# Narrow attention: ScalarE's copies ahead of its exponentials, last rows of the rotary matrices by transfers, gathers in another step of the loop

**Trace summary.** How to read it: one execution, slowest core, us unless ns; L and a number is a source line. 1 busy time by engine, 2 the same in 40 slices (tenths; PEclk the granted TensorE clock), 3 DMA queues, 4 the chain that set the end, 5 groups by cost and what they waited for, 6 DMA issues and landing times. The chain is left out here.

```text
span 1649.1 us, 44211 instructions
## 1 busy us (share of the span) xinstructions
PE 1381.9 (84%) x15744; PEld 1100.1 (67%) x15744; DVE 1138.1 (69%) x4095; ACT 798.6 (48%) x1969; POOL 743.5 (45%) x1085
## 2 busy tenths in 40 slices
PE   1688888847999997968999999999854787866998
PEld 0466666735666665946778777778643666656998
DVE  5567766478888754658887878877545666656777
ACT  1355554634555543415565556565432665543332
POOL 3776774145444311136666666666436444230000
PEclk9899999867999997979999999999975999967999
DMA  4423331036555410010000000000005444200000
GB/s 124 124 79 89 100 89 36 2 114 180 153 159 166 147 39 1 1 39 2 2 1 2 2 2 2 2 1 2 2 7 137 131 128 129 60 1 4 17 16 16
DMA packets 79768, 95.17 MB, mean 58 GB/s; under 512 B 11281, under 2 KB 70993, under 8 KB 74200
## 3 DMA queue, kind: packets, MB, share of 16 engines
q1 hardware_dynamic: 72488, 90.13, 18.9%
q10 hardware_dynamic: 7088, 2.51, 0.6%
HBM read 70.10 MB, written 21.00 MB: 55 GB/s over the span
## 5 line engine op out<-in xcount | busy, mean ns | idle before, releaser
L1233 POOL TENSOR_TENSOR rot_qk<-rot_turns 128x512 f32<-128x512 f32 x128 | 163.8, 1280 | 160.9 <-DVE rot_turns L1354 157.9
L602 ACT ACTIVATE cross_expT<-cross_scoreB 128x512 f32<-128x512 f32 x256 | 151.5, 600 | 131.6 <-PE cross_scoreB L792 117.9
L723 DVE CUSTOM_DVE_ANT_0 self_seen<-self_scoreA,v_causal 128x128 bf16<-128x128 f32 x512 | 113.5, 281 | 79.4 <-PE self_scoreA L792 79.4
L1271 ACT COPY rot_pT<-rot_turn 128x512 f32<-128x512 f32 x128 | 81.8, 639 | 161.5 <-PE rot_out L1432 156.3
L1224 POOL TENSOR_TENSOR rot_probs<-rot_probs,rot_inv 128x512 f32<-128x512 f32 x128 | 132.9, 1040 | 24.7 <-DVE rot_inv L1317 22.5
L1251 ACT ACTIVATE rot_probs<-rot_score,rot_negmax 128x128 f32<-128x128 f32 x512 | 142.1, 435 | 0.0
L723 DVE CUSTOM_DVE_ANT_0 cross_seen<-cross_scoreA,cross_mask_q 128x128 bf16<-128x128 f32 x512 | 117.4, 286 | 34.6 <-PE cross_scoreA L792 34.6
L716 DVE TENSOR_REDUCE cross_negmax<-cross_scoreA 128x4 f32<-128x512 f32 x128 | 87.5, 688 | 73.1 <-PE cross_scoreA L792 71.3
L1354 DVE TENSOR_TENSOR rot_turns<-rot_proj,v_rope_cos 128x512 f32<-128x512 f32 x128 | 87.8, 686 | 56.0 <-PE rot_proj L1007 55.9
L792 PE MATMUL cross_scoreA<-cross_ks,cross_qs 125*128 125x128 bf16 x1024 | 104.5, 228 | 21.3 <-DMA cross_ks<-mask_scratch 8.3
L505 POOL TENSOR_SCALAR_AFFINE_SELECT self_expT<-self_expT 128x512 f32<-128x512 f32 x128 | 80.4, 634 | 70.9 <-ACT self_expT L602 70.0
(11 more groups left out here) (306 smaller groups left out, 4007.5 us busy)
## 6 DMA issues: line engine op xcount, KB each, us to landing
stack_scratch<-cross_part SPq DMA_DIRECT2D x32, 384.0 KB, 2.6
cross_qs<-stack_scratch SPq DMA_DIRECT2D x64, 192.0 KB
cross_ks<-stack_scratch SPq DMA_DIRECT2D x64, 192.0 KB
stack_scratch<-self_part SPq DMA_DIRECT2D x16, 384.0 KB
self_qs<-stack_scratch SPq DMA_DIRECT2D x32, 192.0 KB
self_ks<-stack_scratch SPq DMA_DIRECT2D x32, 192.0 KB
v_w_up<-in_L_ffn_up_weights SPq DMA_DIRECT2D x9, 512.0 KB, 6.7
v_w_down<-in_L_ffn_down_weights SPq DMA_DIRECT2D x9, 512.0 KB, 7.5
```

Source lines behind the costliest of these rows:

```text
L602: act.activation(expT[:, j % 4, :], scoreB[j % 2][:], ACT.Exp).then_inc(exp_done, 1)
L723: dve.tensor_tensor_reduce(seen[:, (8 * k + u) % 3, i, :], scoreA[u % 2][:, i * S:(i + 1) * S], hidden, -1.0, 3e38, ALU.add, ALU.min, to[: ...
L1233: pool.tensor_tensor(qk[:, n % 2, u % 2, u // 2], turns[:, i % 2, 0], turns[:, i % 2, 1, ::-1, :], ALU.add).then_inc(rotated, 1)
L1271: act.copy(pT[:, un % 2, :], turnb[:]).then_inc(pT_ready, 1)
```

**Old kernel.**

| what | value |
|---|---|
| time, median of 3 | 1645.86 us (1645.46 to 1646.17) |
| profiled execution: its own time, its span | 1650.84 us, 1649.1 us |
| busy: TensorE / VectorE / ScalarE / GpSimd | 1381.9 / 1138.1 / 798.6 / 743.5 us |
| self-attention, 180 to 220 us: TensorE / VectorE / ScalarE / GpSimd busy | 34.90 / 28.41 / 22.65 / 29.18 us of 40 |
| first cross-attention, 540 to 580 us | 38.20 / 30.73 / 21.95 / 14.22 us of 40 |
| its last full steps, 580 to 620 us | 39.75 / 21.84 / 18.85 / 4.09 us of 40 |
| second cross-attention, 1320 to 1360 us | 32.99 / 26.15 / 25.20 / 17.82 us of 40 |
| TensorE passes into `lateb` from `less_last`, w_up | x8, median 594 ns, 585.0 to 624.3 us |
| granted clock, share of full | 1.00 in all four stretches |
| SyncE's gathers into `self_qs` | 192.0 KB each, two large ones a pair |

**Computes.**

```python
x = x + attn0(ln(x))            # self-attention, 16 heads of 8, causal: narrow_attention "self"
x = x + xattn0(ln(x), ctx)      # cross-attention with a full mask:      narrow_attention "cross0"
x = x + ffn0(ln(x))             # expand, butterfly, gelu, butterfly, contract
x = x + attn1(ln(x))            # rotary attention: q = x @ wq.T + bq, the same for k and v, 16 heads of 64
x = x + xattn1(ln(x), ctx)      # cross-attention with a row mask:       narrow_attention "cross1"
x = x + experts(ln(x))          # shared part and top 2 of 8 experts
```

**Modification.** ScalarE does `copy_out` and `copy_onT` ahead of the exponential of their slot. In self-attention the transfer of the maxima rows is issued by SyncE (`max_rows`), between its gathers of queries and keys and at the end of the step, and no longer by ScalarE. In the second cross-attention SyncE's loop gathers pair `t - 1` after writing it in step `t`, where it gathered pair `t - 2` at the start of the step. The rotary matrices get the last row taken off by GpSimd, from a copy of it that a transfer spreads over all partitions, and their last row is then overwritten by the bias with another transfer; ScalarE and VectorE split them from SBUF, two steps earlier for the last of them.

```diff
@@ SyncE
+            def max_rows(n, b):
+                sp.wait_ge(front_emptied, filled(f"max{b}", n))
+                sp.dma_start(qs[MAXROW:MAXROW + 3, n % LANES, :, b * S:(b + 1) * S], mT[:, n % 2, b, :]).then_inc(
+                    m_rows[b][n % 2], 16)
...
+                if kind == "cross1":
+                    if has(t - 1):
+                        write_parts(t - 1)
+                else:
+                    if has(t - 2):
+                        lane_free(t - 2)
+                        stack_queries(t - 2, (t - 2) % LANES)
+                    if own and has(t - 4):
+                        max_rows(t - 4, 1)
+                    if has(t - 2):
+                        stack_keys(t - 2, (t - 2) % LANES)
+                    if has(t - 1):
+                        write_parts(t - 1)
                 if cross and t and has(t + 1):
...
                     load_ctx(t + 1)
+                if kind == "cross1":
+                    if has(t - 1):
+                        lane_free(t - 1)
+                        stack_queries(t - 1, (t - 1) % LANES)
+                        stack_keys(t - 1, (t - 1) % LANES)
...
+                if own and has(t - 3):
+                    max_rows(t - 3, 0)
...
-                    if t == NP:
+                    if t == NP + 1:
...
                             sp.dma_start(whole_weights(v, i), a[name]).then_inc(late_loaded[i], 16)
                             for half in range(2):
-                                sp.dma_start(bias_half(v, i, half), a["L1_attn_b" + name[1]][:, half * 512:(half + 1) * 512]
-                                             ).then_inc(late_loaded[i], 16)
+                                sp.dma_start(last_spread(v, i, half), a[name][P - 1:P, half * 512:(half + 1) * 512].to_broadcast(
+                                    [P, 512])).then_inc(late_loaded[i], 16)
+                    for i, name in enumerate(LATE):
+                        if t == NP + 2 + (i + 1) // 2:
+                            sp.wait_ge(less_done, 2 * i + 2)
+                            sp.dma_start(whole_weights(v, i)[P - 1:P], a["L1_attn_b" + name[1]]).then_inc(bias_loaded[i], 16)
@@ GpSimd
+                    if masked and (t - NP, u) in less_at:
+                        i, half = less_at[t - NP, u]
+                        pool.wait_ge(late_loaded[i], 16 * 3)
+                        pool.tensor_tensor(half_of(i, half), half_of(i, half), last_spread(v, i, half), ALU.subtract).then_inc(less_done, 1)
@@ ScalarE
-                act.wait_ge(front_emptied, filled(f"max{b}", n))
-                act.dma_start(qs[MAXROW:MAXROW + 3, n % LANES, :, b * S:(b + 1) * S], mT[:, n % 2, b, :]).then_inc(
-                    m_rows[b][n % 2], 16)
+                if not own:
+                    act.wait_ge(front_emptied, filled(f"max{b}", n))
+                    act.dma_start(qs[MAXROW:MAXROW + 3, n % LANES, :, b * S:(b + 1) * S], mT[:, n % 2, b, :]).then_inc(
+                        m_rows[b][n % 2], 16)
...
+                    if u == 0 and masked and has(t - 6):
+                        copy_onT(t - 6, 1)
+                    if u == 3 and has(t - 5):
+                        copy_out(t - 5, 1)
                     if u == 5 and masked and has(t - 5):
                         copy_onT(t - 5, 0)
+                    if u == 7 and has(t - 4):
+                        copy_out(t - 4, 0)
                     if has(e):
                         i = 8 * e + j
                         act.wait_ge(b_ready, i + 1)
                         if i >= 4:
                             act.wait_ge(pv_done, i - 3)
                         act.activation(expT[:, j % 4, :], scoreB[j % 2][:], ACT.Exp).then_inc(exp_done, 1)
-                    if u == 0 and masked and has(t - 6):
-                        copy_onT(t - 6, 1)
...
-                    if u == 3 and has(t - 5):
-                        copy_out(t - 5, 1)
...
-                    if u == 7 and has(t - 4):
-                        copy_out(t - 4, 0)
@@ ScalarE and VectorE, the two parts of the matrices
+                    if masked and (t - NP, u) in split_at:
+                        i, half = split_at[t - NP, u]
+                        act.wait_ge(less_done, 2 * i + half + 1)
+                        act.wait_ge(bias_loaded[i], 16)
+                        act.activation(of_part(LATE[i], 0, half), half_of(i, half), ACT.Copy, scale=late_scale[LATE[i]]).then_inc(highs, 1)
@@ TensorE
-                        pe.matmul(lateb[:], v["less_last"][:], whole_weights(v, i)[:, at], start=True, stop=False)
-                        pe.matmul(lateb[:], v["last_row"][:], bias_half(v, i, half), start=False, stop=True).then_inc(less_done, 1)
```

More of the change, by code:

```diff
@@ L356, in narrow_attention @@
             lateb = bank("lateb")
-            down_turned, up_high, less_done, highs, lows = (sem("down_turned"), sem("up_high"), sem("less_done"),
-                                                            sem("highs"), sem("lows"))
-            late_part = lambda t: (LATE[(t - NP - 1) // 2], (t - NP - 1) % 2) if 0 <= t - NP - 1 < 2 * len(LATE) else None
+            down_turned, up_high, less_done, highs = (sem("down_turned"), sem("up_high"), sem("less_done"),
+                                                            sem("highs"))
+            less_at = {(2, 1): (0, 0), (2, 3): (0, 1), (2, 5): (1, 0), (2, 7): (1, 1), (3, 1): (2, 0), (3, 3): (2, 1)}
+            split_at = {(3, 4): (0, 0), (3, 6): (0, 1), (4, 1): (1, 0), (4, 3): (1, 1), (4, 4): (2, 0), (4, 6): (2, 1)}
+            bias_loaded = several("bias_loaded", len(LATE))
+            half_of = lambda i, half: whole_weights(v, i)[:, half * 512:(half + 1) * 512]
             of_part = lambda name, low, half: v[name][:, low, 4 * half:4 * half + 4, :].rearrange("p j e -> p (j e)")
@@ L413, in set_rows @@
                     sp.dma_start(qs[56:59, r], ones).then_inc(ones_rows[r], 16)
-            for t in range(STEPS):
[L416 to L432, removed]
+            def max_rows(n, b):
+                sp.wait_ge(front_emptied, filled(f"max{b}", n))
+                sp.dma_start(qs[MAXROW:MAXROW + 3, n % LANES, :, b * S:(b + 1) * S], mT[:, n % 2, b, :]).then_inc(
+                    m_rows[b][n % 2], 16)
@@ new lines, in write_parts, with lane_free @@
+            def write_parts(n):
+                sp.wait_ge(part3, n + 1)
+                if has(n - 2):
+                    sp.wait_ge(stacked[(n - 2) % LANES], STACKED * ((n - 2) // LANES + 1))
+                sp.dma_start(scratch[n % 2].rearrange("s c d h t -> (d h) (s c) t"),
+                             part[:, n % 2].rearrange("p s c t -> p (s c) t")).then_inc(scr_written[n % 2], 16)
+            def lane_free(n):
+                if n < LANES:
+                    set_rows(n)
+                sp.wait_ge(scr_written[n % 2], 16 * (n // 2 + 1))
+                if has(n - LANES):
+                    sp.wait_ge(b_ready, 8 * (n - LANES + 1))
@@ L751, in _ @@
                         dve.tensor_tensor(v["W_up"][:, 1, :], v["up_odd"][:], v["W_up"][:, 0, :].bitcast(F32), ALU.subtract)
[L752 to L756, removed]
+                    if masked and (t - NP, u - 1) in split_at:
+                        i, half = split_at[t - NP, u - 1]
+                        dve.wait_ge(highs, 2 * i + half + 2)
+                        dve.scalar_tensor_tensor(of_part(LATE[i], 1, half), half_of(i, half), late_scale[LATE[i]],
+                                                 of_part(LATE[i], 0, half).bitcast(F32), ALU.mult, ALU.subtract)
                     if masked and u in (0, 2, 4, 7) and 0 <= operation(t, u) < 54:
@@ L1018, in whole_weights, with last_spread @@
     return v["w_up"][:, i, :] if i < 2 else v["w_down"][:, 0, :]
[L1021 to L1024, removed]
+def last_spread(v, i, half):
+    return [v["w_down"][:, 1, half * FH:(half + 1) * FH], v["products"][:, half, :],
+            v["down_even" if half else "up_even"][:]][i]
 def butterfly_operation(eng, v, side, k, part, loaded, chain, other):
```

**Effect.** Change in run time: -1.7%.

The changed kernel takes 1618.67 us (median of 4 runs, 1615.16 to 1621.35), where the kernel before takes 1645.68 us: a ratio of 0.9834, 95% interval 0.9815 to 0.9853, or 27.0 us less. The profiled execution itself took 1621.35 us, with a span of 1619.6 us.

A forecast was written before the change was run, and what follows sets the result against it. The prediction took TensorE's idle time, and its own work where full, to bound the three attention phases: 13 + 10 + 6 + 7 = 36 us, taken as 32 us for returning waits, giving 1614 us, range 1601 to 1631 us.

The forecast's parts named there:

- Self-attention, 13 us: Self-attention: copies ahead of exponentials save 12 us (26 waits of 0.78 us), ScalarE's dropped issue of the maxima rows 1 us.
- Second cross-attention, 10 us: Second cross-attention: copying the output bank ahead of the exponential saves 10 us, with half given back at one of two places.
- 6 us of products: First cross-attention: four rotary-matrix products leave TensorE where it is full, each four partly overlapping passes of about 0.6 us; some 6 us.
- 7 us at its end: End of the first cross-attention: the last two rotary-matrix products hold the phase's end, so removing them saves 7 us more.
- Gathers in another step, 0 us: SyncE's queue keeps the order write, context, gather, so 0 us; the 8.3 us wait for the first keys stays.
- The slower way that was named: Self-attention: maxima rows queue on SyncE behind two 192 KB query gathers; 32 late rows, over 2 us each, about 1665 us; slower 0.03.

**Why the prediction held in the sum and missed in the second cross-attention.**

The time fell by 27.0 us to 1618.67 us where 32 us and 1614 us were forecast. The main cause is the order of ScalarE's copies: with the copies alone put back behind the exponentials the kernel took 1632.16 us, 13.5 us more. The second is the rotary matrices without products: with these put back the kernel took 1630.25 us, 11.6 us more. With the maxima rows of the self-attention issued by ScalarE again it took 1620.40 us, 1.7 us more. That the three add up to 26.8 us of the 27.0 is partly chance: the two changes to ScalarE's work overlap (put back one at a time they cost 6.9 and 1.7 us in the self-attention, and together they had saved 12.3), and a whole time can be off by 2 or 3 us by chance.

- *Self-attention, 13 us.* Right in the sum: the phase shortened by 12.3 us. It was said that taking the copy out from behind the 0.60 us exponential frees the single output bank, for 12 us, and the issue taken off ScalarE gives 1 us. With the issue back on ScalarE the phase gave 10.7 of the 12.3 us. With the copies back behind the exponentials and only the issue moved it gave 5.5, so 1 us was far too little for the issue by itself and fair for what it adds to the order (1.7). The waits of TensorE for the copy fell by 18.8 us, from 20.2 to 1.4; against that stand new waits for VectorE's reciprocals (5.4 us) and for GpSimd's split of the maxima (4.5 us more), which had been hidden; some smaller waits fell too.
- *Second cross-attention, 10 us.* This is the step that failed; the phase gained 3.9 us. It was said that of the two copies of a step the second keeps most of what it frees, and that half is given back at the other, as a wait for ScalarE's copy of `hT`. The waits for `hT` stayed at 1.5 us in the phase. Before the change TensorE waited about 1.55 us for the copy at slot 7 and 0.37 us for the one at slot 3:

```profile
1328.55 0.64 PE L838 MATMUL cross_outb<-cross_expT,cross_vals 128*32 128x128 f32 x16 [1.58 <-ACT cross_oS L570]
1333.78 0.64 PE L838 MATMUL cross_outb<-cross_expT,cross_vals 128*32 128x128 f32 x16 [0.37 <-ACT cross_oS L570]
```

The new order took the 0.37 us away and 0.5 us of the other (up to 0.55 us had been estimated for each). All the copy waits of the phase fell from 28.8 to 14.9 us, more than the 10 us that were counted, so the miss lies in what came in their place. The 1.06 us that are left stand at slot 7, behind ScalarE's issue of the maxima rows:

```profile
1323.12 0.25 ACT L592 CAST cross_mT<-cross_frontb 48x128 bf16<-48x128 f32 x1
1323.40 0.73 ACTq L595 DMA_DIRECT2D cross_qs<-cross_mT  x1
1324.22 0.37 ACT L607 COPY cross_oS<-cross_outb 128x256 f32<-128x256 f32 x1 [0.85 <-ACT cross_mT L592]
```

But moving that issue does not give the rest. With only the issue moved behind the copy in this phase, the copy waits vanished (14.9 us to none) and the phase took 231.7 us, not less than 229.6: the waits for those rows rose from 14.9 to 29.1 us. A score of the next step needs the rows, and one of them took 4.3 us from the start of its issue to TensorE's release, of which the issue itself is 0.73. What TensorE stops waiting for at the copy, it waits for at the rows. Before the change these waits were 9.1 us, 4.2 of them once at the start of the phase. No run took the issue off ScalarE and sent the rows as early as before, so what such a change would give stays open.

Longer waits for the rows went with a lower clock. In the changed kernel two waits follow each other, 1.06 us for the copy and 1.42 us for the rows; the granted clock is 1.00 before them, 0.80 in the 5 us with the second wait and 0.52, close to the 1.2 GHz level, in the next 5:

```profile
1330.00:1335.00 5.00, 4.68 (x72) 3.60 (x71) 3.76 (x9) 3.60 (x9) 2.40 (x6) 1.00 0.45 125
1335.00:1340.00 5.00, 2.85 (x35) 2.18 (x36) 2.49 (x8) 2.49 (x7) 3.15 (x7) 0.80 0.58 165
1340.00:1345.00 5.00, 5.00 (x57) 3.83 (x54) 2.53 (x5) 2.48 (x6) 0.85 (x4) 0.52 0.47 117
```

TensorE was busy 167.4 us in the phase for the same 2304 matmuls that took 164.0 us before; with 29.1 us of waits for rows it was busy 168.8 us, and with the rows issued by SyncE and 43.9 us of waits, 172.3. For small waits the link is loose: with the copies back behind the exponentials the waits for rows were 12.5 us and the busy time 162.6. So the account is: copy waits 13.9 us less, rows 5.8 us and `mpart` 1.3 us more, busy time 3.5 us more, in all 3.3 us of the 3.9 measured.
- *First cross-attention, 6 us of products and 7 us at its end.* The sum was right: 12.5 us. No run separates the two terms. Putting the products back costs 8.9 us in the phase while the copies are first; with the copies behind the exponentials the matrices give 12.2 us (292.3 to 280.1). VectorE's last part of `wvT`, which had begun 7.3 us behind the last update of `v_moments`, now begins 3.1 us ahead of it. It was also said that the larger transfers fit in idle time. They didn't: 3 MB, where 1.5 MB had been, ran at 342 GB/s beside a row transfer that ScalarE had issued at 565.50 us, and TensorE waited for it 3.41 us, until 573.86 us. Over the stretch of the loads TensorE stood still for 1.7 to 3.4 us in each of the five profiles that have them there; beside the 1.5 MB it was 0.5 us in the kernel before and 1.4 us with the products put back. So the larger loads go with some 1 to 2 us more of standing. But 3.4 us in one piece came in one execution alone. With the loads held back by one wait TensorE still waited 1.58 us for the same row, then stood still for 3.7 us once the loads ran, and the kernel took 1625.19 us. That the loads ate the order's gain in this phase (3.7 us without the new matrices, 0.3 with them) fits the size, but it was not isolated, and the phase varies by 1.4 us by itself.
- *Gathers in another step, 0 us.* Right by the traces: SyncE's queue is the same sequence, and the 8.3 us wait for the first keys is now 8.0 us.
- *The slower way that was named*, rows of the maxima late behind the gathers on SyncE, did not come in self-attention. TensorE's one wait of 2.2 us for such a row is gone there, and a row whose copy starts at 202.65 us is issued by SyncE at 202.93 us. It came when the second cross-attention was given the same: 16.7 us longer, 43.9 us of waits for rows, one of them issued 2.9 us after its copy had started. The mechanism was a real one, in another phase. Its price was off: 32 rows at 2 us each on top of 1614 us are 1678 us, not 1665.

On why a row of 12 KB takes so long beside a gather, the Trainium skill, "DMA: Bandwidth & Descriptors", section "Issuing engines are not separate DMA queues", says that transfers started by different engines end on the same 16 DMA engines and interleave, and that a second issuing engine saves only the issue time. The traces fit this without proving it: ScalarE's row, issued 0.95 us ahead of the first of SyncE's 3 MB and behind its gathers, took 8.4 us, and 6.5 us with these loads held back, but in four more profiles with the loads it took 5.8 to 6.9 us.

**What to carry to other kernels.**

When an engine serves one buffer that TensorE waits on, put that service ahead of its other work and look at what stands directly ahead of it then, a transfer issue included; but before counting the wait as gained, find the wait that comes next in the same step (here the maxima rows, with 9.1 us already in the profile), because what is freed at the first can come back at the second. Two cures for the same wait (order, and less work on the engine) overlap: 10.7 and 5.5 us alone were 12.3 together. A loop that was rewritten with the same order in one engine's queue changed nothing in the traces, and a burst of loads for a later phase went here with 1.7 to 3.4 us in which TensorE stood still in the present one, so loads are not free because an engine's queue has room.

**What the runs showed of the hardware.**

A row transfer of 12 KB takes long beside other transfers, and not always equally long. In the second cross-attention one took 4.3 us from its issue to the release of TensorE (1334.39 to 1338.66 us). In the first cross-attention the row of the second half of the 14th pair took 8.4 us in the changed kernel (565.50 to 573.86 us), with 3 MB of loads right behind it in SyncE's queue, 5.8 to 6.9 us in four other profiles with these loads, and 6.5 us (566.50 to 573.04 us) with the loads held back. The stall of 3.7 us in the kernel with the loads held back cost TensorE's speed as well: the granted clock was 0.50 in the 5 us behind it, with TensorE busy throughout. In the changed kernel it was 0.84 in the 5 us with the stall of 3.4 us and 0.82 in the next. The changed kernel's runs spread over 6.2 us (1615.16 to 1621.35) where the four of the kernel before spread over 0.7 us; later runs of the kernel before spread over 5.4 us, so this is not shown to belong to the change.
